# Attention over a context of 1,500 rows, taken by two sequences instead of one

### What is the reference?

```python
def _L1_xattn_ref(hidden_states, memory_tokens, memory_mask):
    B, S, D = hidden_states.shape
    scale = 1.0 / jnp.sqrt(jnp.asarray(D, hidden_states.dtype))
    scores = jnp.einsum('bsd,bmd->bsm', hidden_states, memory_tokens) * scale
    scores = jnp.where(memory_mask[:, None, :], scores, neg_inf)
    attn = jax.nn.softmax(scores, axis=-1)
    readout = jnp.einsum('bsm,bmd->bsd', attn, memory_tokens)
    valid_b = jnp.any(memory_mask, axis=-1)
    return jnp.where(valid_b[:, None, None], readout, jnp.zeros_like(readout))

x = x + _L0_attn_ref(_layernorm(x), ...)
x = x + _L0_xattn_ref(_layernorm(x), ctx_2048, ...)
x = x + _L0_ffn_ref(_layernorm(x), ...)
x = x + _L1_attn_ref(_layernorm(x), ...)
x = x + _L1_xattn_ref(_layernorm(x), ctx_2048, mask_BxS2_bk0)
x = x + _L1_ffn_ref(_layernorm(x), ...)
```

### What was edited?

The memory attention takes two sequences at a time. A pair's scores, mask, softmax and readout lie in partitions 0 to 63 and 64 to 127 of the same tiles, 56 rows used of each 64, and the queries are padded with zeros. The sum of the exponentials comes with the exponential, and one operation scales the scores and adds the mask. Each of the two buffers holds a pair; the second one lies where its loads have to wait for the end of the block before (`rows_ready`). In DRAM the context of a sequence is laid out with one row of 12 KB for each partition. A plain load is two transfers, of 112 and of 13 partitions. The loops on the engines are unrolled. The cross attention's chunk loads read the same DRAM tensors, 3 KB of each 12 KB row.

```diff
+ROWS = 64
+EVEN = 112
...
-    put("second", np.eye(N, PAIR, N))
+    put("place", np.concatenate([np.eye(ROWS, PAIR)[:N], np.zeros((ROWS - N, PAIR)), np.eye(ROWS, PAIR, N)[:N],
+                                 np.zeros((ROWS - N, PAIR))]))
...
+        e_ctxn = [sy("e_ctxn0", [TP, 2, NCH, CH, C])]
+        e_ctxT = [sy("e_ctxT0", [P, 2, NCH, CT, CH * TP])]
+        mask8 = sy("mask8", [P, NP, SC], U8)
+        mask_add = sy("mask_add", [P, SC]); mask_count = sy("mask_count", [P, NP])
+        unset = sy("unset", [P, 1])
+        e_q = sy("e_q", [P, CT, B, ROWS])
         late = ExitStack()
         sl = place(late)
...
+        e_S = sl("e_S", [P, 2, SC])
+        e_PT = sl("e_PT", [TP, TT, P]); e_max = sl("e_max", [P, 2]); e_Z = sl("e_Z", [P, NP])
+        e_r = sl("e_r", [P, NP]); e_O = sl("e_O", [P, NP, C])
+        e_ctxT.append(sl("e_ctxT1", [P, 2, NCH, CT, CH * TP]))
+        e_ctxn.append(sl("e_ctxn1", [TP, 2, NCH, CH, C]))
...
-                return a[name][b, c] if isinstance(b, int) else \
-                    a[name][bass.ds(b, 1), c].rearrange("o p k t -> (o p) k t")
+                return a[name][b, :, c] if isinstance(b, int) else \
+                    a[name][bass.ds(b, 1), :, c].rearrange("o p k t -> (o p) k t")
...
+            sp.wait_ge(S["p_used"], NH)
+            for s in range(2):
+                sp.dma_start(mask8[s * ROWS:(s + 1) * ROWS].rearrange("p i t -> p (i t)"),
+                             a["mask_rows"][s].partition_broadcast(ROWS)).then_inc(S["ld_mask"], 16)
             sp.wait_ge(S["f_had_ps"], 12)
...
+            def memory_loads(j):
+                if j == 1:
+                    sp.wait_ge(S["rows_ready"], TURNS.index("e") + 1)
+                if j >= 2:
+                    sp.wait_ge(S["e_scores"], j - 1)
                 for s in range(2):
-                    memory_loads(2 * pair + s + 1, (s + 1) % 2)
-            memory_loads(B - 1, 1)
+                    sp.dma_start(e_ctxT[j % 2][:, s], a["ctxT"][2 * j + s])\
+                      .then_inc(S[f"ld_e_ctxT{j % 2}"], 16)
+                if j >= 2:
+                    sp.wait_ge(S["e_pv"], j - 1)
+                for s in range(2):
+                    for rows_of in (slice(0, EVEN), slice(EVEN, TP)):
+                        sp.dma_start(e_ctxn[j % 2][rows_of, s], a["ctxn"][2 * j + s][rows_of])\
+                          .then_inc(S[f"ld_e_ctxn{j % 2}"], 16)
+            for j in range(NP):
+                memory_loads(j)
...
+            pool.wait_ge(S["p_used"], NH)
+            pool.memset(unset[:], -1e30)
+            pool.memset(e_q[:, :, :, N:ROWS], 0.0).then_inc(S["e_cleared"], 1)
...
+            def additive_mask(j):
+                wait(act, "e_masked", j)
+                act.activation(mask_add[:], mask8[:, j, :], ACT.Identity, bias=unset[:], scale=1e30)\
+                   .then_inc(S["e_mask_add"], 1)
+            act.wait_ge(S["ld_mask"], 32)
+            act.wait_ge(S["e_cleared"], 1)
+            additive_mask(0)
             act_rsqrt(act, link, "e_ln", PAIR, NP)
...
+            for h in range(CT):
+                act.wait_ge(S["turned"], CT * TURNS.index("e") + h + 1)
+                act.copy(e_q[:, h, :, 0:N], PS[:, h, 0:TOK].rearrange("p (b n) -> p b n", n=N))\
+                   .then_inc(S["kept"], 1)
+            def memory_exp(j):
+                act.wait_ge(S["e_max"], j + 1)
+                act.activation(e_S[:, j % 2], e_S[:, j % 2], ACT.Exp, bias=e_max[:, j % 2:j % 2 + 1],
+                               accum_out=e_Z[:, j:j + 1]).then_inc(S["e_exp"], 1)
+            def keep_turned_exps(j):
+                for q in range(3):
+                    act.wait_ge(S["e_pT_ps"], 3 * j + q + 1)
+                    wait(act, "e_pv", j)
+                    act.copy(e_PT[:, 4 * q:4 * q + 4, :], PS[0:TP, 4 + q, :].rearrange("p (t n) -> p t n", n=P))\
                        .then_inc(S["e_pT"], 1)
...
+            for j in range(NP):
+                memory_exp(j)
+                if j + 1 < NP:
+                    additive_mask(j + 1)
+                keep_turned_exps(j)
...
+            def memory_scores(j):
+                pe.wait_ge(S[f"ld_e_ctxT{j % 2}"], 32 * (j // 2 + 1))
+                wait(pe, "e_masked", j)
                 for c in range(NCH):
-                    if c == NCH - 1:
-                        ready_to_turn(b - 1)
                     for h in range(CT):
-                        last = pe.matmul(PS[0:N, c, 0:CH * TP], e_q[:, s, h, :], e_ctxT[:, s, c, h, :],
-                                         start=(h == 0), stop=(h == CT - 1))
+                        for s in range(2):
+                            last = pe.matmul(PS[s * ROWS:(s + 1) * ROWS, c, 0:CH * TP], e_q[:, h, 2 * j + s, :],
+                                             e_ctxT[j % 2][:, s, c, h, :], start=(h == 0), stop=(h == CT - 1))
                 last.then_inc(S["e_scores"], 1)
...
+            def turn_exps(j):
+                pe.wait_ge(S["e_exp"], j + 1)
+                wait(pe, "e_pT", 3 * j)
+                for q in range(3):
+                    for t in range(4 * q, 4 * q + 4):
+                        last = pe.transpose(PS[0:TP, 4 + q, (t % 4) * P:(t % 4 + 1) * P],
+                                            e_S[:, j % 2, t * TP:(t + 1) * TP], ident)
                     last.then_inc(S["e_pT_ps"], 1)
-                pe.wait_ge(S[f"ld_e_ctxn{s}"], (b // 2 + 1) * 16 if isinstance(b, int) else (b - s) * 8 + 16)
-                wait(pe, "e_O", b - 1)
+            def memory_readout(j):
+                pe.wait_ge(S[f"ld_e_ctxn{j % 2}"], 64 * (j // 2 + 1))
+                wait(pe, "e_O", j)
                 for t in range(TT):
...
+                    if t % 4 == 0:
+                        pe.wait_ge(S["e_pT"], 3 * j + t // 4 + 1)
+                    for s in range(2):
+                        last = pe.matmul(PS[s * ROWS:(s + 1) * ROWS, 7, 0:C], e_PT[:, t, s * ROWS:(s + 1) * ROWS],
+                                         e_ctxn[j % 2][:, s, t // CH, t % CH, :], start=(t == 0), stop=(t == TT - 1))
                 last.then_inc(S["e_pv"], 1)
...
+            memory_scores(0)
+            for j in range(NP):
+                if j + 1 < NP:
+                    memory_scores(j + 1)
+                turn_exps(j)
+                memory_readout(j)
+            pe.wait_ge(S["e_O"], NP)
             for i in range(NP):
-                for s, place_ in enumerate((ident[0:N, 0:PAIR], const("second", N))):
-                    last = pe.matmul(PS[0:PAIR, 2 + i // 2, (i % 2) * C:(i % 2) * C + C], place_, e_O[:, 2 * i + s, :],
-                                     start=(s == 0), stop=(s == 1))
+                last = pe.matmul(PS[0:PAIR, 2 + i // 2, (i % 2) * C:(i % 2) * C + C], const("place"), e_O[:, i, :],
+                                 start=True, stop=True)
...
+                link(dve.tensor_reduce(mask_count[:], mask8[:], AX.X, ALU.add))
+                link(dve.tensor_scalar(mask_count[:], mask_count[:], 0.5, None, ALU.is_gt))
...
+            count_mask()
+            def mask_scores(j):
+                s = j % 2
+                dve.wait_ge(S["e_scores"], j + 1)
+                dve.wait_ge(S["e_mask_add"], j + 1)
+                wait(dve, "e_pT_ps", 3 * (j - 1))
+                dve.scalar_tensor_tensor(
+                    e_S[:, s].rearrange("n (c k) -> n c k", c=NCH), PS[:, 0:NCH, 0:CH * TP], 1.0 / float(np.sqrt(C)),
+                    mask_add[:].rearrange("n (c k) -> n c k", c=NCH), ALU.mult, ALU.add).then_inc(S["e_masked"], 1)
+                dve.wait_ge(S["e_masked"], j + 1)
+                link(dve.tensor_reduce(e_max[:, s:s + 1], e_S[:, s], AX.X, ALU.max))
                 dve.tensor_scalar(e_max[:, s:s + 1], e_max[:, s:s + 1], -1.0, None, ALU.mult).then_inc(S["e_max"], 1)
...
+            def inverse_exps(j):
+                dve.wait_ge(S["e_exp"], j + 1)
+                link(dve.reciprocal(e_r[:, j:j + 1], e_Z[:, j:j + 1]))
+                link(dve.tensor_scalar(e_r[:, j:j + 1], e_r[:, j:j + 1], mask_count[:, j:j + 1], None, ALU.mult))
+            def scale_readout(j):
+                dve.wait_ge(S["e_pv"], j + 1)
+                dve.tensor_scalar(e_O[:, j, :], PS[:, 7, 0:C], e_r[:, j:j + 1], None, ALU.mult).then_inc(S["e_O"], 1)
+            mask_scores(0)
+            inverse_exps(0)
+            for j in range(NP):
+                if j + 1 < NP:
+                    mask_scores(j + 1)
+                    inverse_exps(j + 1)
+                scale_readout(j)
...
+        "ctxn": v["ctx_2048"].reshape(B, NCH, CH, TP, C).transpose(0, 3, 1, 2, 4),
+        "ctxT": v["ctx_2048"].reshape(B, NCH, CH * TP, CT, P).transpose(0, 4, 1, 3, 2),
+        "mask_rows": v["mask_BxS2_bk0"].reshape(NP, 2, SC).transpose(1, 0, 2).reshape(2, NP * SC),
```

(76 more changed lines are left out.)

### What does the profiler show before the change?

The page is one execution under the profiler, slowest core; times in us unless marked ns, Lnnn a source line. Parts: engine busy times, 40 slices in busy tenths (PEclk is TensorE's granted clock), DMA queues, the critical chain, the costliest instruction groups (busy, mean ns, idle before and its releaser), DMA issues. The chain is left out here.

```text
span 1638.5 us, 17767 instructions
## 1 busy us (share of the span) xinstructions
PE 1379.3 (84%) x6346; PEld 1046.6 (64%) x6346; DVE 1166.6 (71%) x1510; ACT 650.7 (40%) x1002; POOL 243.4 (15%) x111
## 2 busy tenths in 40 slices
PE   7415889889999999999899899899966797576678
PEld 3312445567889878788798798787865754333345
DVE  6976666665987977969969879779687375353343
ACT  2114565434462643643625526436343414231111
POOL 0940000211112012012120120120121200010000
PEclk9657899799999999999999999999989899788889
DMA  6000000221001010010010110101120402235500
GB/s 249 1 0 0 23 23 22 87 101 31 20 29 59 10 49 28 17 46 23 19 58 9 40 46 9 49 28 46 44 96 19 193 0 79 89 101 161 158 31 12
DMA packets 23263, 86.28 MB, mean 53 GB/s; under 512 B 1912, under 2 KB 2024, under 8 KB 21240
## 3 DMA queue, kind: packets, MB, share of 16 engines
q1 hardware_dynamic: 23216, 85.66, 15.7%
HBM read 79.69 MB, written 5.96 MB: 52 GB/s over the span
## 5 line engine op out<-in xcount | busy, mean ns | idle before, releaser
L1210 PE MATMUL PS<-Ph,ctxn_high 125*128 125x448 f32 x384 | 150.2, 391 | 40.7 <-DVE Pl L1866 40.0
L778 ACT ACTIVATE sqx<-PS 125x512 f32<-125x512 f32 x192 | 109.7, 598 | 168.2 <-DVE kss L1821 97.2
L596 POOL TENSOR_TENSOR ctxn_low<-ctxn_raw,ctxn_high 125x768 fp32r<-125x768 f32 x32 | 73.1, 2285 | 587.8 <-ACT ctxn_high L771 587.8
L1210 PE MATMUL PS<-wkh,ctxT_high 128*125 128x512 f32 x384 | 154.2, 402 | 3.8 <-ACT sqx L778 2.6
L1211 PE MATMUL PS<-wkl,ctxT_high 128*125 128x512 f32 x384 | 152.6, 397 | 0.0
L1212 PE MATMUL PS<-wkh,ctxT_low 128*125 128x512 f32 x384 | 152.5, 397 | 0.0
L1210 PE MATMUL PS<-Qph,ctxT_high 128*125 128x448 f32 x384 | 143.8, 374 | 3.4 <-DVE Sx L1912 3.4
L1212 PE MATMUL PS<-Ph,ctxn_low 125*128 125x448 f32 x384 | 145.0, 378 | 0.0
L1211 PE MATMUL PS<-Pl,ctxn_high 125*128 125x448 f32 x384 | 144.9, 377 | 0.0
L1212 PE MATMUL PS<-Qph,ctxT_low 128*125 128x448 f32 x384 | 141.7, 369 | 0.0
L1211 PE MATMUL PS<-Qpl,ctxT_high 128*125 128x448 f32 x384 | 141.4, 368 | 0.0
(11 more groups left out here) (310 smaller groups left out, 2684.1 us busy)
## 6 DMA issues: line engine op xcount, KB each, us to landing
ctxT_raw<-in_ctxT SPq DMA_DIRECT2D x32, 375.0 KB, 2.9
ctxn_raw<-in_ctxn SPq DMA_DIRECT2D x32, 375.0 KB
e_ctxT<-in_ctxT SPq DMA_DIRECT2D x8, 1500.0 KB, 23.3
e_ctxn<-in_ctxn SPq DMA_DIRECT2D x8, 1500.0 KB
wproj_raw<-in_wproj SPq DMA_DIRECT2D x2, 2048.0 KB, 11.2
qx_d<-qxTi SPq DMA_DIRECT2D x4, 896.0 KB, 4.1
qxb<-qx_d SPq DMA_DIRECT2D x8, 448.0 KB, 6.2
wx_q<-in_wx_q SPq DMA_DIRECT2D x1, 2048.0 KB, 12.7
```

Of the source, the lines that this page charges most:

```text
L778: act.activation(sqx[:, k, :], PS[0:TP, 2 * (t % 2) + k, :], ACT.Square)\
L1210: pe.matmul(out, high, rhs_high, start=start, stop=False)
```

### How fast was the old version?

| | before |
|---|---|
| time, median of 3 (lowest to highest) | 1641.72 us (1640.13 to 1643.9) |
| profiled execution: time / span | 1640.33 us / 1638.5 us |
| TensorE matmul busy | 1379.3 us (84%) |
| VectorE busy | 1166.6 us (71%) |
| ScalarE busy | 650.7 us (40%) |
| GpSimd busy | 243.4 us (15%) |
| memory attention, 1432 to 1578 us: TensorE / VectorE / ScalarE busy | 110.95 / 61.98 / 33.04 us |
| the same stretch: granted TensorE clock, DMA share, rate | 0.85, 0.44, 127 GB/s |

### What was expected?

The prediction took transfers to bound the memory stage before, and TensorE after the change. With a pair's matmuls overlapping, 1641.7 us less 74 for the stage and 2 for the placing products gave 1566 us, between 1552 and 1599.

### Faster or slower?

Faster: a run takes 4.5% less time than it did.

The changed kernel takes 1566.74 us (median of 4, 1565.52 to 1571.76) against 1640.93 us; the ratio is 0.9552 (95% interval 0.9526 to 0.9577). Its profiled execution took 1567.16 us, with a span of 1565.4 us.

A forecast was written before the change was run, and what follows sets the result against it.

The forecast's parts named there:

- Transfers bound the kernel before: Memory attention, 1432.6 to 1577.6 us: transfers bound it, with three waits for turned context, the first of 20.5 us.
- The plain load's 125 rows as the slow phase: Memory-stage loads: 126 to 130 GB/s on five of sixteen engines is plain context, whose 125 rows don't divide by sixteen.
- Long rows as the way to 430 GB/s: Memory-stage loads: rows of 12 KB should bring the engines near 430 GB/s, from 220 to 240 in the fast phase.
- All engines at work on the plain load, so 18.4 MB in 43 to 51 us, which no longer set the end: Loads for pairs 1 to 3: 43 us at 430 GB/s, 51 at an estimated 360; TensorE sets the end instead.
- Overlap of a pair's matmuls, given 0.65: Memory stage: matmuls on separate output halves overlap, scores and readout halve, 13 us a pair with transposes; 1566 us, chance 0.65.
- Pairs with serial matmuls would give a stage of 103 us and 1597 us: Memory stage without overlap: four pairs 95 us, 103 with slower first scores and mask wait; 1641.7 - 43 - 2 = 1597.
- Slower, 1648 us, if all loads stayed at 127 GB/s: Memory-stage loads: 18.4 MB would take 145 us, the stage end at 1585, the kernel at 1648; slower given 0.03.
- 74 us off the stage, which leaves 71, and 2 us off the placing products behind it: Memory stage ends near 1500 us and the placing of 3.7 us halves: 1641.7 - 74 - 2 = 1566.
- the term for waits and clock: Memory stage with overlap: waits between loads in two buffers and a lower clock add some 12 us.

### Why was the prediction right?

Predicted were 1566 us, 1552 to 1599; measured were 1566.74 us, a ratio of 0.9552 (0.9526 to 0.9577). The main cause lies in the memory stage, the memory attention of the second layer, which shrank from 145.0 to 76.9 us. The context comes to it twice, turned (128 partitions, for the scores) and plain (125 partitions, for the readout). With the new transfers alone and one sequence at a time the stage took 107.9 us and the kernel 1604.3 us, from 1640.9. With pairs added, but the matmuls of a pair's two sequences one after the other, they took 94.0 and 1585.9 us. With these matmuls in turns, so that they overlap, they took 76.9 and 1566.7 us. Taken in this order the transfers gave 37.1 us of the stage, the pairs without overlap 13.9 us and the overlap 17.1 us. Both changes were needed: with the pairs and the old transfers the kernel took 1611.0 us.

- **Transfers bound the kernel before: right.** With faster transfers alone TensorE's idle time in the stage fell from 34.6 to 8.1 us; with the pairs in place and the old transfers it still waited 55 us for loads.
- **The plain load's 125 rows as the slow phase: right.** Put back alone into the changed kernel, one transfer of 125 rows brought back 126 to 141 GB/s on three tenths of the engines; the stage took 104.9 us instead of 76.9, and the kernel 1601.1 us.
- **Long rows as the way to 430 GB/s: wrong.** With rows of 3 KB put back and the split kept, the turned context came at up to 411 GB/s and the memory stage lasted 76.8 us against 76.9. The 220 to 240 GB/s that the forecast read as the rate of short rows was not that; turned and plain loads in flight at once would give it, which is argued, not shown.
- **All engines at work on the plain load, so 18.4 MB in 43 to 51 us, which no longer set the end: wrong in size.** The plain load did get the engines, at shares of 0.8 and more, but they moved 200 to 265 GB/s while shown as busy, about half of the turned load's rate. The queue needed about 65 us, from 1428 to 1493 us, and TensorE still waited 18.0 us for turned context. The number of 112 rows is not the reason: with a split of 120 and 5 the rate was the same and the time 1575.3 us.
- **Overlap of a pair's matmuls, given 0.65: right, and full.** Scores and readout covered 29.5 and 21.6 us instead of 56.4 and 43.0, with passes of the same length. It hangs on the order: with the two sequences of a pair one after the other, they covered 41.1 and 39.1 us and the kernel took 1585.9 us.
- **Pairs with serial matmuls would give a stage of 103 us and 1597 us: too long.** The kernel with the two sequences of a pair one after the other is this case; it took 94.0 us in the stage and 1585.9 us in all. A pair's twelve transposes, put at 2.6 us, took 1.6, and its readout, put at 10.7 us, 9.8.
- **Slower, 1648 us, if all loads stayed at 127 GB/s:** not so even with the old transfers. Under the pairs they moved the 18.4 MB at 168 GB/s on average (1431 to 1541 us), and the kernel took 1611.0 us.
- **74 us off the stage, which leaves 71, and 2 us off the placing products behind it.** The stage gave 68.1 us. Its terms were 13 us for a pair and some 12 us for waits and a lower clock. At a granted clock of 1.00 a pair takes 12.1 us (5.27 for scores, 1.50 for transposes, 5.36 for readout), 48.5 us for four, an estimate; the scores at lower clocks add 8.4 us and idle time 20.0 us. So the term for waits and clock was mis-sized, 28 us instead of 12, because the transfers still bind. That the total was hit to 1 us is in part luck: of the 5.9 us that the stage lacked, 2.6 us gained ahead of it, which nothing in the forecast names, and 2.4 instead of 2 us behind it made up for half, and the kernel before was measured 0.8 us below the 1641.7 us from which the forecast starts.

### What carries over to other kernels?

Look at the DMA share beside the rate: 127 GB/s at three tenths of the engines says that a transfer is dealt to too few of them. A split of its rows (125 into 112 and 13) took 28.0 us off the stage here, while longer rows took nothing off it. Matmuls that fill half of the output partitions can be put in pairs on the two halves, but they have to be issued in turns; the order alone was worth 17.1 us of the stage. Count a wait of TensorE at more than its length: after 9.1 and 8.9 us of waiting a pair's scores ran at a granted clock of 0.66 and 0.65 and took 7.9 and 8.0 us, where they took 5.27 us at 1.00. And size the next limit by a rate measured for that very transfer, not for its neighbour: the plain load ran at half of the turned load's rate.

### What was not expected of the hardware?

- All engines busy doesn't mean the full rate: plain loads of 112 and of 120 rows ran at about 200 to 265 GB/s at shares of 0.8 and more, and turned loads at 410 to 431 GB/s at the same shares. With three tenths of the engines, five of sixteen, the plain load reached 127 to 135 GB/s, 25 to 27 GB/s for an engine, as much as the turned load's 430 GB/s over sixteen; with all sixteen at work and nothing else in flight it ran at 210 to 217 GB/s, some 13 for an engine. The reason is open.
- Runs of 3 KB loaded at up to 411 GB/s, nearly the 431 GB/s of rows of 12 KB.
- Passes on the two halves of the output partitions overlap wholly: 32 passes of scores for a pair took 5.27 us at a granted clock of 1.00 (changed kernel with rows of 3 KB), and 16 passes for one sequence took 5.26 us at the same clock (kernel before with the new transfers alone).
